# One transformer layer on one core: the feature sum taken as the diagonal of a float32 matmul, and the output bias and residual moved into the output projection

### What does this kernel compute?

```python
Q = rope(Q, rot_dim)
K = rope(K, rot_dim)
A = jnp.sum(feature_map(K) * V, axis=-2)      # feature_map: K over its own norm; A has 256 numbers
Y = A[:, None, :] * Q
Y = jnp.einsum('bsd,ed->bse', Y, W_out) + b_out
return Y + X
...
x = _layernorm(x + _L0_attn_ref(x, ...), axis=-1)
x = _layernorm(x + _L0_ffn_ref(x, ...), axis=-1)
```

### What was edited?

What it does:

- The product K times V on DVE goes. ACT writes V times `krec` into `z` (`v_scaled`, new line 429), and PE multiplies K (stationary) by that (moving), both float32, 128 by 128 per feature block; the wanted sums are the diagonal. DVE reads the diagonal out by multiplying with the identity and adding up, one instruction per block (new line 654, `diag` and `acol`).
- All 16 matmuls of the feature sum stand ahead of the second half of Q in PE's list; before, half of them stood between its two blocks.
- POOL rotates K of tiles 0 to 5 in three pairs, DVE tiles 6 and 7 as one pair, behind `kv_out(7)`.
- The doubling on ACT and the three `residual` additions on POOL go. `first_sum` becomes one instruction that doubles x and adds the projection. The bias comes as one more matmul per tile, `out_bias`, with 33 rows (a row of ones by the high and one by the low part of b_out), which opens the bank. POOL makes those parts (`bo_parts`) from a new 33x256 load, and `b_rows` shrinks from 768 to 512 columns.
- On DVE the scaled weights `wo_lo` stand ahead of the products of Q's second half; on ACT `wo_hi` stands ahead of the copies of Q's second half.

The core of the diff:

```diff
-        POOL_ROTATES = ((0, 2), (2, 3), (4, 6), (6, 7))
-        DVE_ROTATES = (3, 7)
+        POOL_ROTATES = ((0, 2), (2, 4), (4, 6))
+        DVE_ROTATES = (6, 8)
...
-            sp.dma_start(brow[:], b_rows.partition_broadcast(P)).then_inc(l_brow, 16)
+            sp.dma_start(bkv[:], b_rows.partition_broadcast(P)).then_inc(l_brow, 16)
             load_x_t(2)
             load_x_t(3)
+            sp.dma_start(bo[:], b_out).then_inc(l_bo, 16)
...
+            pool.wait_ge(l_bo, 16)
+            g.tensor_copy(bo_parts[:], bo[:]).then_inc(bo_hi_ok, 1)
+            pool.wait_ge(bo_hi_ok, 1)
+            g.tensor_tensor(bo_parts[OUT_LOW:OUT_LOW + 1, :], bo[OUT_LOW:OUT_LOW + 1, :],
+                            raw(bo_parts[OUT_LOW:OUT_LOW + 1, :]), ALU.subtract).then_inc(bo_ok, 1)
...
-            residual(0, TPH)
...
-            residual(4, 6)
-            residual(6, 8)
...
+            def v_scaled(t):
+
+                act.wait_ge(krec_ok, t // TPH + 1)
+                a.activation(z[:, t, :], kv[:, t, D:2 * D], ACT.Copy, scale=krec[:, t:t + 1]).then_inc(vs_ok, 1)
+
+            for t in range(TPH):
+                k_square(t)
+            k_norm(0)
+            k_square(4)
+            k_square(5)
+            v_scaled(0)
+            v_scaled(1)
+            k_square(6)
+            v_scaled(2)
+            v_scaled(3)
+            k_square(7)
+            k_norm(1)
...
             kv_out(5)
-            kv_product(1)
-            kv_product(2)
+            k_reciprocal(0)
             kv_out(6)
-            kv_product(3)
-            k_reciprocal(0)
             kv_out(7)
-            rotate(7)
+            dve.wait_ge(kv_ok, T)
+            rotate(*DVE_ROTATES)
             k_reciprocal(1)
-            for t in range(4, T):
-                kv_product(t)
...
+            dve.wait_ge(a_mm, 1)
             for k in range(KD):
+                v.scalar_tensor_tensor(out=diag[:, k, :], in0=ps[:, 2 + k, 0:P], scalar=1.0, in1=ident[:],
+                                       op0=ALU.mult, op1=ALU.mult, accum_out=acol[:, k:k + 1]).then_inc(acol_ok, 1)
...
-                    v.tensor_tensor(z[:, t, :], ps[:, 4 + t % 4, 0:D], acc[:, t, :], ALU.add).then_inc(z_ok, 1)
+                    v.scalar_tensor_tensor(out=z[:, t, :], in0=acc[:, t, :], scalar=2.0, in1=ps[:, 4 + t % 4, 0:D],
+                                           op0=ALU.mult, op1=ALU.add).then_inc(z_ok, 1)
...
-                        last = nc.tensor.matmul(ps[:, 2 + k, 0:1], z[:, t, tile(k)], krec[:, t:t + 1],
-                                                start=t == 0, stop=t == T - 1)
+                for k in range(KD):
+                    last = nc.tensor.matmul(ps[:, 2 + k, 0:P], kv[:, t, tile(k)], z[:, t, tile(k)],
+                                            start=t == 0, stop=t == T - 1)
...
             pe.wait_ge(kv_ok, T)
-            feature_sum(0)
+            for t in range(T):
+                last = feature_sum(t)
+            last.then_inc(a_mm, 1)
             q_block(1, 0)
-            feature_sum(1).then_inc(a_mm, 1)
             q_block(1, 1)
...
+            def out_bias(t):
+                nc.tensor.matmul(ps[:, 4 + t % 4, 0:D], ones[:], bo_parts[:], start=True, stop=False)
...
+            for t in range(TPH):
+                out_bias(t)
             pe.wait_ge(wo_lo_ok, KD)
```

122 lines of the change are left out of this document (58 added, 64 removed).

### What did one profiled run look like?

How to read it: one execution, slowest core, us unless ns; L and a number is a source line. 1 busy time by engine, 2 the same in 40 slices (tenths; PEclk the granted TensorE clock), 3 DMA queues, 4 the chain that set the end, 5 groups by cost and what they waited for, 6 DMA issues and landing times.

```text
span 150.5 us, 2427 instructions
## 1 busy us (share of the span) xinstructions
PE 135.8 (90%) x802; PEld 118.9 (79%) x802; DVE 105.7 (70%) x233; ACT 77.3 (51%) x146; POOL 67.6 (45%) x81
## 2 busy tenths in 40 slices
PE   4999979955999899999999999999999999999920
PEld 4778859825987579897898998998998998989910
DVE  0549899996598938899955965745965654638991
ACT  4515966017076894168064264264265265297571
POOL 3004899913999807048306606707507606000310
PEclk9999997555599999999999999999999999999996
DMA  4899940000003130004000400400300000000034
GB/s 133 213 321 419 387 185 4 0 0 0 2 4 121 44 119 0 0 0 139 4 0 0 139 4 2 139 0 0 139 0 0 0 0 0 4 0 0 0 121 158
DMA packets 4698, 10.55 MB, mean 70 GB/s; under 512 B 545, under 2 KB 2641, under 8 KB 4433
## 3 DMA queue, kind: packets, MB, share of 16 engines
q1 hardware_dynamic: 4688, 10.43, 20.1%
HBM read 9.38 MB, written 1.05 MB: 69 GB/s over the span
## 4 chain that ended last, share of the span: by engine, by line
PE 64%; DVE 20%; DMA 5%; ACT 3%; SPq 3%; issue 1%; ACTq 0%; DVEq 0%
PE ps L878 21%; PE ps L879 20%; PE ps L880 20%; DMA wq<-in_w_q_t 5%; DVE z L607 4%; DVE qa L648 2%; DVE kv L588 2%; SPq L257 2%; DVE x L727 2%; DVE z L678 1%; ACT gT_lo L425 1%; DVE stats L849 1%; DVE fT_lo L699 1%; DVE qb L656 1%; DVE acc L752 1%
## 5 line engine op out<-in xcount | busy, mean ns | idle before, releaser
L738 DVE TENSOR_TENSOR gT_lo<-kv,gT_hi 128x512 fp32r<-128x512 f32 x30 | 26.1, 884 | 26.1 <-ACT gT_hi L509 26.0
L352 POOL TENSOR_TENSOR w_hi<-wraw,zero 128x512 fp32r<-128x512 f32 x16 | 18.9, 1181 | 41.2 <-PE ps L880 41.2
L878 PE MATMUL ps<-w_hi,gT_hi 128*128 128x256 f32 x120 | 33.7, 281 | 0.1
L880 PE MATMUL ps<-w_hi,gT_lo 128*128 128x256 f32 x120 | 33.4, 279 | 0.0
L879 PE MATMUL ps<-w_lo,gT_hi 128*128 128x256 f32 x120 | 33.4, 278 | 0.0
L878 PE MATMUL ps<-fT_hi,w_hi 128*128 128x512 f32 x64 | 25.5, 399 | 0.3 <-DVE fT_lo L699 0.3
L879 PE MATMUL ps<-fT_lo,w_hi 128*128 128x512 f32 x64 | 25.4, 396 | 0.0
L880 PE MATMUL ps<-fT_hi,w_lo 128*128 128x512 f32 x64 | 25.3, 395 | 0.0
L507 ACT ACTIVATE kv<-ps,b_now 128x512 f32<-128x512 f32 x16 | 11.0, 690 | 24.7 <-PE ps L880 24.5
L878 PEld LDWEIGHTS ps<-w_hi,gT_hi 128*128 128x128 f32 x120 | 22.7, 189 | 1.1 <-issue 0.4
L752 DVE SCALAR_TENSOR_TENSOR acc<-ps,comb,acc 128x256 f32<-128x256 f32 x53 | 22.6, 475 | 1.0 <-PE ps L880 0.7
(11 more groups left out here) (139 smaller groups left out, 243.1 us busy)
## 6 DMA issues: line engine op xcount, KB each, us to landing
wraw<-in_expert_w SPq DMA_DIRECT2D x8, 512.0 KB, 3.4
xT<-in_x_t SPq DMA_DIRECT2D x4, 256.0 KB, 5.6
acc<-in_x_tok SPq DMA_DIRECT2D x1, 1024.0 KB, 9.5
rT<-in_rope_t SPq DMA_DIRECT2D x1, 1024.0 KB, 10.8
out<-z SPq DMA_DIRECT2D x4, 256.0 KB, 2.2
wkv<-in_w_kv_t SPq DMA_DIRECT2D x2, 256.0 KB, 3.6
rtok<-in_rope_tok SPq DMA_DIRECT2D x1, 512.0 KB, 7.8
brow<-in_b_rows SPq DMA_DIRECT2D x1, 384.0 KB, 6.4
```

Source lines behind the costliest of these rows:

```text
L352: g.tensor_tensor(w_hi[:, slot, cols], src, zero[:].to_broadcast([P, 2 * D]), ALU.add).then_inc(w_part, 1)
L738: v.tensor_tensor(low, h[:, i, :], raw(high), ALU.subtract).then_inc(g_lo_ok, 1)
L878: nc.tensor.matmul(dst, lh, rh, start=k == 0, stop=False)
L880: last = nc.tensor.matmul(dst, ll, rh, start=False, stop=k == len(terms) - 1)
```

### How long did it take before?

| | |
|---|---|
| time of the kernel before, 3 runs | 152.6 us median (152.34 to 152.65) |
| span of the profiled execution, first to last instruction | 150.5 us |
| time outside the span (152.6 less 150.5) | 2.1 us |
| mean granted TensorE clock | 0.934 |
| busy: PE, DVE, ACT, POOL | 135.8, 105.7, 77.3, 67.6 us |

### What was expected?

The prediction took DVE, waiting some 5 us for POOL ahead of the projection, as the bound. Tile 3's split 6.4 us earlier, less 0.6 for one more collision, gave 5.8: 152.6 to 146.8 us, own range 146.0 to 148.2, overall 144.8 to 149.8.

### Did it help?

Change in run time: -3.4%.

| | before | changed |
|---|---|---|
| median on the same chip | 152.47 us (152.17 to 152.65, 4 runs) | 147.1 us (146.1 to 147.34, 4 runs) |
| ratio, 95% interval | | 0.9662 (0.9623 to 0.97) |
| span of the profiled execution | 150.5 | 145.5 |
| mean granted clock | 0.934 | 0.972 |

The kernel is faster by 5.4 us, against 5.8 in the forecast, and the time lies in the forecast's own range. The two profiled executions are 5.0 us apart: every execution on record takes 1.8 us more than its span (147.34 for 145.5), so the one profiled before was probably that of 152.34 us, a little under its median, and the one after is a little over its own.

The account below looks back on a forecast made before the run.

Parts of the forecast that it names:

- What bounded the kernel: Up to 35.57 us: DVE is late, its two-input SBUF instructions waiting some 5 us for POOL's running ones.
- Start of the DVE run and feature sum: Behind the first reciprocal: kv complete near 19.1, krec at 22.7, feature sum complete near 25.1 us.
- DVE up to wo_lo: DVE from qa to the scaled weights: wo_lo ends at 28.6 us against 35.57, 7.0 us earlier.
- Is PE ready then?: PE ahead of the output projection: ready at 28.3 us, or 31.1 at the lower clock.
- What is late next: Q's second half: first_sum(0) at 31.6 to 32.5, x1's tile 3 split at 40.6 us, 6.4 earlier.
- 8.0 of its own work: DVE from first first_sum to tile 3's split: 9.63 us less 1.6 of being held by PE's tiles.
- the second rival: Clock falls after PE stands still between projection tiles 3 and 4, lasting into the experts; 149.2 us, chance 0.20.
- The last pair: Its normalisation on DVE, 2.33 us for two, meets POOL's splits again and was taken as unchanged.
- more comes free: DVE meets POOL less often; last pair's normalisation costs 0.8 us instead of 2.33; 145.2 us, chance 0.15.
- The lower clock moves into the experts: Low clock lasts into the experts' first products, five us of dense work costing 2.4; 149.2 us, chance 0.20.
- No change: Products and POOL had not held wo_lo, and ACT with eight more scalings becomes late; 152.6 us, chance 0.03.
- slower: The clock stays low deep into the dense stage, 13 us of it giving 153.5 us; chance 0.06.

Follow-up runs that it names:

- before_bias: The kernel before with only the bias part: out_bias and doubled x in first_sum, no doubling on ACT or residual on POOL; 151.22 us, no ratio given.
- residual_back: The changed kernel with the doubling back on ACT and the residual additions back on POOL, no out_bias; 149.82 us, ratio 0.982.
- products_dve: The changed kernel with K times V again on DVE and the feature sum with one moving column; 150.37 us, ratio 0.9883.
- combined: The changed kernel with POOL's q_pass_low(1) after DVE's qb, high matmuls of tiles 4 and 5 first, nine start fill rounds instead of eight; 144.57 us, ratio 0.9513.
- warm_gap: The changed kernel with six float32 identity matmuls filling PE's idle time ahead of tile 4 of the projection; 147.13 us, ratio 0.9659.
- products_warm: products_dve with ten float32 identity matmuls in PE's wait ahead of the feature sum's tile 4; 148.43 us, ratio 0.9745.

### Why was the prediction right, point by point?

**What bounded the kernel.** Shown for DVE's time. The waits of DVE for POOL were named as some 5 us, 2.1 in qa and 3.0 in the products. qa's went in before_bias and came back in residual_back (2.2 us); of the products' 3.0 us, 2.2 are gone in products_dve, where POOL had one instruction beside them. In the kernel's time these are not one to one: before_bias is 1.7 us shorter for 2.1 us of qa and 2.7 at wo_lo, and a part of what the products are worth comes over the clock.

**Start of the DVE run and feature sum.** Right to 0.3 us. The inner terms were off in two ways that cancelled: of the six rotations five took 0.28 to 0.55 us and one 1.37 (20.63, beside POOL's 1.27), and qa, which was to wait for that same POOL instruction until 24.0, did not (0.68 us at 22.41). other(0) on POOL came at 20.57 and not at 22.1, so the one collision came one instruction earlier. The width of the matmul cost nothing, as the records of before had said.

**DVE up to wo_lo.** 29.25 for 28.6. The term for one more collision, 0.6 as half of 1.3, stood in the sum; it came whole: 1.88 us where both together take 0.88 without POOL (31.98 in before_bias).

**Is PE ready then?** Right, with the end at the high clock: ready at 28.56, for 28.3. The clock did not fall at 24.8. PE waited 0.7 us.

**What is late next.** First sum at 32.19, in the middle of 31.6 to 32.5; POOL's last low part at 34.26, for 33.6 to 34.3. The step that failed is the next one: "8.0 of its own work", from the first first_sum to the split of tile 3, with nothing for waits of DVE. It took 10.4 (32.19 to 42.59). I had subtracted the 1.6 us that PE's tiles had held DVE, and put none in their place, though the second rival had PE stand still ahead of tile 4. DVE waited 1.67 us for tile 5 at 38.15, behind PE's 1.88 and behind matmuls at half the clock, and 0.20 at 41.84. Its own work took 8.5 us and not 8.0: the weights, which I had called no hindrance, let POOL begin its splits at 34.23, and two of DVE's `shift` instructions of 128x2 met them (0.72 us at 34.56, 0.75 at 38.68, against 0.16 for the third). With the 0.2 added for first_sum the term was short by 2.2 us, and 42.59 lies outside 39.8 to 41.3.

**The last pair.** "I take it as unchanged" was wrong by 1.1 us: 1.20 us where it had been 2.33. POOL's splits were over at 44.13, and only two small instructions of it (0.39 and 0.73 us) ran beside the pair; this is the condition of the rival *more comes free*, which had 0.8. It does not hold in every variant: in combined the pair took 2.30 us again. So the sum of 6.4 less 0.6 became 4.4 at tile 3 and 5.7 at the end of the last pair. The span kept 5.0: expert 0 begins 4.4 us earlier, and the next 0.6 are gained between there and the first expert matmul behind those with `gpad` (53.70 before, 48.72 now), of the last pair's 1.1. From that matmul on both profiles take 96.8 us. A term too small by 2.2 us and one too large by 1.1 lie behind a total that is off by 0.8; that it came so close is in part luck.

**The sums.** Three of the prediction's do not come out of their own terms. 31.6 to 32.5, 8.0 and 0.2 (0 to 0.5) make 39.6 to 41.0 for tile 3, in the middle 40.3 and not 40.6, so the forecast would have been 146.5. Five us at half speed cost 2.5 and thirteen 6.5, so the two rivals on the clock stand for 149.3 and 153.3. And the 2.1 us outside the span were 1.8. None of these moves the time out of the range or changes a rival.

**The rivals.** *The lower clock moves into the experts* came in part: PE stood still between tiles 3 and 4 as it says, the clock fell behind it, but for 3.5 us within the projection, where POOL and DVE were the late ones; by the profile of warm_gap it is worth about 1 us. That it can reach the experts is shown by products_warm, in one execution. *No change* and *slower* have nothing for them: PE waited 0.7 us for wo_lo where it had waited 3.51, and from 46.4 to 137 us the clock is 1.00.

**What the parts are worth**, by taking each back: the products 3.1 us (2 of them through the clock), the bias part 1.2 to 2.7, the order 0 to 1.4. The share in the clock is what I had not priced: I took the gain to be DVE's waits, and some 2 of the 3.1 us that the products are worth come over PE's clock. How much of the 5.4 us a kernel before with its pauses filled would gain, no run shows.
